# Perceiver kernel, opening: key projection in fp16 halves, a wait between two weight transfers, small tables issued later, softmax ahead of the natural tile

## The chip, the cores and the metric

One core of one Trainium2 chip runs the whole program. The metric is the device time of one execution in microseconds (us). The engines are called as the profile calls them: PE (TensorE matmuls), PEld (its weight loads), DVE (VectorE), ACT (ScalarE), POOL (GpSimd) and SP (SyncE, which here only issues DMAs). Each runs its own list of instructions in order, and semaphores tie the lists together.

## The reference, cut to what matters

```python
def _L0_xattn_ref(k, v, q, Wk, Wv, bv, Wq, bq, Wo, bo):      # k = v = ctx_1024 (1, 25088, 512), q = layernorm(x) (1, 256, 512)
    kp = jnp.einsum('bsd,ed->bse', k, Wk)
    vp = jnp.einsum('bsd,ed->bse', v, Wv) + bv
    qp = jnp.einsum('bsd,ed->bse', q, Wq) + bq
    scores = jnp.einsum('bqd,bkd->bqk', qp, kp) * (1.0 / jnp.sqrt(jnp.float32(kp.shape[-1])))
    probs = jax.nn.softmax(scores, axis=-1)
    ctx = jnp.einsum('bqk,bkd->bqd', probs, vp)
    return jnp.einsum('bqd,ed->bqe', ctx, Wo) + bo
x = x + _L0_xattn_ref(ctx_1024, ctx_1024, _layernorm(x), ...)
x = x + _L0_attn_ref(_layernorm(x), W1, W2, bias, table)      # x @ W1 + causal_conv_21_taps(x) @ W2 + bias
x = x + _L0_ffn_ref(_layernorm(x), ...)                       # 2 shared experts + 8 routed, top 2
```

256 tokens attend to 25,088 context rows. The change touches only the start of the first of the three lines.

## The kernel before

The keys are never projected. The projected queries (qpT, feature on partitions) are multiplied with Wk once instead, so that scores = qT^T x context^T. The context is read in 28 tiles of 896 rows (NG, GK), each twice from HBM: transposed (rawT, 1792 KB) for the scores and natural (rawN, 1792 KB) for the values. fp16 matmuls work on pairs of halves: ACT rounds to fp16 (hi_t, hi_n: cTh, cNh), DVE subtracts for the rest (lo_t, lo_n: cTl, cNl), and PE adds three products, high by high, high by low and low by high. The two small projections of the opening (project_t, line 1093) are plain fp32.

**Opening.** SP issues, all at once and in this order: x (two halves), the query weights wts[:, 0], the key weights wts[:, 1], seven small tensors (bq, bv, the tap table, the router and three rows spread over all partitions: bo, bias, ebias), then rawT of tiles 0 and 1 and rawN of tile 0 (lines 328 to 355). DVE and ACT normalize x, PE transposes it, and xnT goes back to SBUF. PE then multiplies xnT with the query weights (bank 6), DVE (line 780) and ACT (line 514) add bq, PE multiplies with the key weights (bank 4). ACT rounds to qTh (line 521) and DVE makes qTl (line 786). In the same lists ACT and DVE split rawT of tile 0 ahead of qTh and qTl, and rawT of tile 1 behind them.

**First tile.** ACT then splits rawN of tile 0 (four hi_n, line 488) and only then takes the two softmaxes (line 497: a factor alpha; line 500: ph, the exponentials in fp16; line 503: prob, the same in fp32 with their sum). DVE goes, for each half b of the tokens, reference_max (lines 740 to 746), two lo_n (line 734), prob_lo (line 751, waits for prob).

**Windows.** Window n (1 to 27) does the scores of tile n and the values of tile n-1, on PE in the order scores(n, 0), values(n-1, 0), scores(n, 1), values(n-1, 1). At its head PE waits until cTh and cTl of tile n are whole; ACT and DVE make them in window n-1, so DVE's window holds four lo_t, four lo_n, two reference_max, two prob_lo, two accumulate (lines 758, 765) and, in windows 1 to 8, one square_lo (line 801), the split of half a weight matrix that is needed after the loop. SP turns ph and pl by DMA transposes (pTh, pTl, lines 366 and 368), and in the same list issues the loads of later tiles. In the opening, `load_n(1, 1)` waits for s_res, since its slot still holds x; `turn(0, 0)`, the first transposes, stands right behind it in SP's list.

**POOL** waits for all seven small tensors, adds bo to x (line 444), and then builds 49 diagonal matrices for the convolution, three instructions each (lines 452, 455, 457): 35 (EARLY) at once, the others after the attention.

After the loop come the value and output projections, the mixer and the experts. The change touches nothing there but counts of semaphores.

The order of everything is written out by hand; there is no planner. The lines that pin it are:

```python
            for dst, src in small:
                sp.dma_start(dst, src).then_inc(s_small, 16)
...
            sp.wait_ge(s_res, TB)
            load_n(1, 1)
            turn(0, 0)
...
            pool.wait_ge(s_small, 16 * 7)
...
                pe.wait_ge(s_exp, 2 * n + b - 1)
                scores(n, par, b)
                values(n - 1, 1 - par, b)
```

## Time and profile before

| what | value |
|---|---|
| median of 3 runs | 856.18 us (853.49 to 858.0) |
| the profiled execution | 855.5 us, its span 853.6 us |
| PE busy | 829.3 us, 97% |
| DVE, ACT, POOL busy | 676.0, 490.1, 122.2 us |
| granted TensorE clock, mean | 0.995 of full speed |
| DMA | 199.82 MB, mean 234 GB/s |

The span runs from the first to the last instruction of the profiled execution; 1.9 us of its time lie around the span. Busy time of PE is that of pipelined instructions, so a share of 97% does not mean 97% of peak. A row of the timeline gives start, duration, engine, line, operation, what is written and read, the count of merged instructions, and in brackets the idle time before it and what ended that.

### The profile page before, as it was taken

What the parts mean: (1) busy time and instruction counts of PE and PEld (TensorE: products, weight loads), DVE (VectorE), ACT (ScalarE), POOL (GpSimd) and SP (SyncE); (2) the same over time, 40 slices, a digit from 0 to 9 for tenths busy, and PEclk for the clock granted to TensorE, in tenths of its full rate; (3) what the DMA queues carried; (4) which work ended last, traced back from release to release, by engine and by line L of the source; (5) the groups of instructions that cost most, each with busy time, mean ns of one, the idle gap of its engine ahead of it and who ended that gap; (6) DMA issues with size and microseconds to landing.
All of it is one profiled execution on the core that took longest, in us unless ns stands there. A gap on an engine that the chain in (4) does not pass through costs nothing.

```text
span 853.6 us, 12684 instructions
## 1 busy us (share of the span) xinstructions
PE 829.3 (97%) x4664; PEld 462.0 (54%) x4664; DVE 676.0 (79%) x982; ACT 490.1 (57%) x667; POOL 122.2 (14%) x170
## 2 busy tenths in 40 slices
PE   8999999999999999999999999997999999999997
PEld 7544444444444444444444444564777777755553
DVE  3888888888887887878878875697888757689993
...
GB/s 319 295 277 281 267 296 289 261 250 244 291 291 239 244 257 284 268 237 222 243 275 276 258 146 58 205 1 91 303 272 251 168 198 244 159 267 338 340 132 25
DMA packets 123702, 199.82 MB, mean 234 GB/s; under 512 B 106768, under 2 KB 106768, under 8 KB 108560
## 3 DMA queue, kind: packets, MB, share of 16 engines
...
## 4 chain that ended last, share of the span: by engine, by line
PE 79%; DVE 8%; ACT 4%; issue 3%; POOL 3%; DMA 2%; POOLq 0%; SPq 0%; DVEq 0%; ACTq 0%
PE ps L1104 25%; PE ps L1134 24%; PE ps L1270 11%; PE ps L1286 6%; PE ps L1361 5%; PE ps L1378 3%; DVE cTl L729 2%; PE ps L1093 2%; ACT prob L503 1%; DVE cNl L734 1%; DVE cm L740 1%; DMA wts<-wmats_dram 1%; POOL pl L457 1%; DVE wl L838 1%; ACT ph L500 1%
## 5 line engine op out<-in xcount | busy, mean ns | idle before, releaser
L838 DVE SCALAR_TENSOR_TENSOR wl<-wraw,wh 128x2048 f16<-128x2048 f32 (+1 forms) x63 | 134.8, 2152 | 26.9 <-ACT wh L567 26.9
L1134 PE MATMUL ps<-cNh,pTh 128*128 128x512 f16 x392 | 148.6, 379 | 0.6 <-DMA pTl<-pl 0.6
L1134 PE MATMUL ps<-cNh,pTl 128*128 128x512 f16 x392 | 148.6, 379 | 0.0
L1134 PE MATMUL ps<-cNl,pTh 128*128 128x512 f16 x392 | 148.6, 379 | 0.0
L734 DVE TENSOR_TENSOR cNl<-rawN,cNh 128x1024 f16<-128x1024 f32 x112 | 122.0, 1091 | 0.1
L497 ACT ACTIVATE alpha<-dm 128x1 f32<-128x1 f32 x56 | 11.4, 203 | 192.2 <-DVE dm L746 192.2
L729 DVE TENSOR_TENSOR cTl<-rawT,cTh 128x896 f16<-128x896 f32 x112 | 118.5, 1100 | 3.6 <-ACT cTh L484 3.5
L567 ACT ACTIVATE wh<-wraw 128x2048 f16<-128x2048 f32 x60 | 113.2, 1902 | 12.0 <-PE ps L1134 10.0
L751 DVE TENSOR_TENSOR pl<-prob,ph 128x896 f16<-128x896 f32 x56 | 61.4, 1096 | 71.9 <-ACT prob L503 71.9
L452 POOL TENSOR_SCALAR dtap<-ident,table_sb 128x128 f32<-128x128 f32 x49 | 41.1, 839 | 434.9 <-DMA pTl<-pl 430.3
L488 ACT ACTIVATE cNh<-rawN 128x1024 f16<-128x1024 f32 x112 | 99.6, 941 | 0.9 <-PE ps L1134 0.9
L484 ACT ACTIVATE cTh<-rawT 128x896 f16<-128x896 f32 x112 | 99.7, 944 | 0.0
L1104 PE MATMUL ps<-cTh,qTh 128*128 128x448 f16 x448 | 94.1, 353 | 3.8 <-ACT prob L503 1.7
L1104 PE MATMUL ps<-cTh,qTl 128*128 128x448 f16 x448 | 93.9, 352 | 0.0
L1104 PE MATMUL ps<-cTl,qTh 128*128 128x448 f16 x448 | 93.9, 352 | 0.0
L1104 PEld LDWEIGHTS ps<-cTh,qTh 128*128 128x128 f16 x448 | 43.1, 98 | 49.7 <-issue 7.6
L740 DVE TENSOR_REDUCE cm<-ps 128x1 f32<-128x896 f32 x56 | 60.8, 1085 | 11.4 <-PE ps L1104 11.3
L1104 PEld LDWEIGHTS ps<-cTh,qTl 128*128 128x128 f16 x448 | 43.8, 98 | 40.9
L1104 PEld LDWEIGHTS ps<-cTl,qTh 128*128 128x128 f16 x448 | 43.8, 98 | 40.9
L1134 PEld LDWEIGHTS ps<-cNh,pTh 128*128 128x128 f16 x392 | 38.4, 98 | 46.3 <-issue 1.8
L1134 PEld LDWEIGHTS ps<-cNh,pTl 128*128 128x128 f16 x392 | 38.4, 98 | 46.3
L1134 PEld LDWEIGHTS ps<-cNl,pTh 128*128 128x128 f16 x392 | 38.4, 98 | 44.5
...
## 6 DMA issues: line engine op xcount, KB each, us to landing
wraw<-wexp_dram SPq DMA_DIRECT2D x60, 1024.0 KB, 6.3
rawT<-ctx_t_dram SPq DMA_DIRECT2D x28, 1792.0 KB, 7.6
rawN<-ctx_nat_dram SPq DMA_DIRECT2D x28, 1792.0 KB, 11.6
...
wts<-wmats_dram SPq DMA_DIRECT2D x2, 1024.0 KB, 9.0
pTh<-ph SPq DMA_TRANSPOSE x56, 3.0
pTl<-pl SPq DMA_TRANSPOSE x56, 3.4
...
```

Source lines behind the costliest of these rows:

```text
L484: nc.scalar.activation(cTh[:, par, c], rawT[:, par, c], ACT.Copy).then_inc(s_hiT, 1)
L488: nc.scalar.activation(cNh[:, par, a:b], rawN[:, par, a:b], ACT.Copy).then_inc(s_hiN, 1)
L567: nc.scalar.activation(wh[:, par, k], landing[k], ACT.Copy, scale=WSC).then_inc(s_whi, 1)
L729: V.tensor_tensor(cTl[:, par, c], rawT[:, par, c], cTh[:, par, c], ALU.subtract).then_inc(s_loT, 1)
L734: V.tensor_tensor(cNl[:, par, a:b], rawN[:, par, a:b], cNh[:, par, a:b], ALU.subtract).then_inc(s_loN, 1)
L740: V.tensor_reduce(cm[:, b:b + 1], psS[:, 2 * b:2 * b + 2, 0:HALF], AX.XY, ALU.max).then_inc(s_cm, 1)
L751: V.tensor_tensor(pl[:, b], prob[:, b], ph[:, b], ALU.subtract).then_inc(s_pl, 1)
L838: last = V.scalar_tensor_tensor(wl[:, par, k, a:b], landing[k][:, a:b], WSC, wh[:, par, k, a:b], ALU.mult, ALU.subtract)
L1104: last = mm(psS[:, 2 * b + h, 0:HALF], q[:, c, b * P:(b + 1) * P], k[:, par, c, h * HALF:(h + 1) * HALF], start=(c == 0 and q is qTh and k ...
L1134: last = mm(psO[:, b, :], p[:, t, b * P:(b + 1) * P], k[:, par, t], start=(t == 0 and p is pTh and k is cNh), stop=(t == KT - 1 and p is pTl))
L1270: last = mm(ps[:, b % 4, m * TOK:(m + 1) * TOK], w13(w, par, m)[:, c, b * P:(b + 1) * P], xt[:, c], start=(c == 0 and w is wh and xt is xT ...
L1286: last = mm(ps[:, 4 + q, :], h[:, b % 4, q * P:(q + 1) * P], w2(w, par)[:, b], start=(b == 0 and h is hh and w is wh), stop=(b == HB - 1 a ...
```

## The change

- The key projection (project_k in place of the second project_t) works on fp16 halves. ACT makes the high half of the key weights (wkh, times 64, two instructions), DVE the low half (wkl, two instructions), both stored where the square of the value weights comes later. ACT evicts the projected queries with bq to fp16 (qph, four instructions), DVE the remainder (qpl, four instructions, in place of two adds to fp32). PE does 48 fp16 matmuls of 128x256 instead of 16 in fp32 (32 records of the profile). The factor 64 is taken out where qTh and qTl are evicted.
- SP waits until the query weights have landed before it issues the key weights; the three context tiles come right behind, and the small tensors behind those.
- bq is issued by ACT's own list at its start, on a semaphore of its own; the small ones are now six.
- POOL's diagonals wait for s_S, the end of the first scores, as well.
- ACT takes softmax(0, 0, 0) ahead of the four hi_n of tile 0 and softmax(0, 0, 1) behind them. DVE does prob_lo(0, 0) right behind the first reference_max, and then two lo_n, the second reference_max, two lo_n, prob_lo(0, 1).
- In the first scores PE waits for cTl only before the products that read it.

Left out of the diff below: the declarations of the five new semaphores, and seven places after the loop where counts of s_ev and s_eva are lower by one.

```diff
--- before.py
+++ after.py
@@ -192,7 +192,8 @@
         xn = prob[:, :, 0:D]
         x_sb = rawN[:, 1, 4:6, :]
         xnT = rawN[:, 1, 0:2, :].rearrange("p a (b t) -> p (a b) t", t=TOK)
-        qpT = rawN[:, 1, 2:4, :].rearrange("p a (b t) -> p (a b) t", t=TOK)
+        qp16 = rawN[:, 1, 2:4, :].rearrange("p a n -> p (a n)").bitcast(F16).rearrange("p (s c t) -> p s c t", s=2, t=TOK)
+        qph, qpl = qp16[:, 0], qp16[:, 1]
 
         late_h = ph[:].rearrange("p b k -> p (b k)").rearrange("p (n k) -> p n k", k=P)
         late_l = pl[:].rearrange("p b k -> p (b k)").rearrange("p (n k) -> p n k", k=P)
...
@@ -329,30 +335,31 @@
             for b in range(TB):
                 sp.dma_start(x_sb[:, b], tok_view(x)[:, b]).then_inc(s_x[b], 16)
             sp.dma_start(wts[:, 0], wmats[0]).then_inc(s_wq, 16)
+            sp.wait_ge(s_wq, 16)
             sp.dma_start(wts[:, 1], wmats[1]).then_inc(s_wk, 16)
-            small = [(bq_sb[:], bq), (bv_sb[:], bv), (table_sb[:], table), (router_sb[:], router),
+
+            def load_t(g, slot):
+                sp.dma_start(rawT[:, slot], ctx_t[g]).then_inc(s_rawT[slot], 16)
+
...
+            load_t(0, 0)
+            load_t(1, 1)
+            load_n(0, 0)
+            small = [(bv_sb[:], bv), (table_sb[:], table), (router_sb[:], router),
                      (bo_b[:], bo.partition_broadcast(P)), (bias_b[:], bias.partition_broadcast(P)),
                      (ebias_b[:], ebias.partition_broadcast(P))]
             for dst, src in small:
                 sp.dma_start(dst, src).then_inc(s_small, 16)
-
...
 
             def load_square(k):
                 need(sp, s_sql, k)
@@ -439,9 +446,10 @@
             nc.gpsimd.tensor_copy(ident16[:], ident[:]).then_inc(s_iota, 1)
             for b in range(TB):
                 pool.wait_ge(s_x[b], 16)
-            pool.wait_ge(s_small, 16 * 7)
+            pool.wait_ge(s_small, 16 * 6)
             for b in range(TB):
                 nc.gpsimd.tensor_tensor(x1[:, b], x_sb[:, b], bo_b[:], ALU.add).then_inc(s_res, 1)
+            pool.wait_ge(s_S, 1)
             for n, (c, j) in enumerate(PE_TAPS):
                 if n == EARLY:
                     for b in range(TB):
@@ -504,29 +512,36 @@
                                      bias=nb[:, par, b:b + 1], scale=SC,
                                      accum_out=rs[:, par, b:b + 1]).then_inc(s_exp, 1)
 
+            act.dma_start(bq_sb[:], bq).then_inc(s_bq, 16)
             root(0)
             root(1)
             act.wait_ge(s_pe, 2)
             nc.scalar.activation(xnT[:, 2:4], cols(4)[:, 2:4], ACT.Copy).then_inc(s_eva, 1)
-            act.wait_ge(s_small, 16 * 7)
-            act.wait_ge(s_pe, 4)
-            for c in (2, 3):
-                last = nc.scalar.activation(qpT[:, c], cols(6)[:, c], ACT.Identity, bias=bq_sb[:, c:c + 1])
-            last.then_inc(s_eva, 1)
+            act.wait_ge(s_bq, 16)
+            act.wait_ge(s_wk, 16)
+            wkh, wkl = square(2)
+            for h in range(2):
+                nc.scalar.activation(wkh[:, 2 * h:2 * h + 2], wts[:, 1, 2 * h:2 * h + 2], ACT.Copy, scale=WSC)\
+                    .then_inc(s_wkh, 1)
+            for h in range(2):
+                act.wait_ge(s_pe, 3 + h)
+                for c in (2 * h, 2 * h + 1):
+                    nc.scalar.activation(qph[:, c], cols(6)[:, c], ACT.Identity, bias=bq_sb[:, c:c + 1]).then_inc(s_qph, 1)
             landed(s_rawT, 0, 0)
             for c in range(DC):
                 hi_t(0, 0, c)
             for h in range(2):
                 act.wait_ge(s_pe, 5 + h)
-                nc.scalar.activation(qTh[:, 2 * h:2 * h + 2], cols(4)[:, 2 * h:2 * h + 2], ACT.Copy).then_inc(s_qh, 1)
+                nc.scalar.activation(qTh[:, 2 * h:2 * h + 2], cols(4)[:, 2 * h:2 * h + 2], ACT.Copy, scale=1.0 / WSC)\
+                    .then_inc(s_qh, 1)
             landed(s_rawT, 1, 1)
             for c in range(DC):
                 hi_t(1, 1, c)
+            softmax(0, 0, 0)
             landed(s_rawN, 0, 0)
             for j in range(PAIRS):
                 hi_n(0, j)
-            for b in range(TB):
-                softmax(0, 0, b)
+            softmax(0, 0, 1)
 
             def square_hi(k):
                 if k < 4:
@@ -774,25 +789,33 @@
             norm(0, x_sb, xn, lambda b: dve.wait_ge(s_x[b], 16))
             dve.wait_ge(s_pe, 1)
             V.tensor_copy(xnT[:, 0:2], cols(4)[:, 0:2]).then_inc(s_ev, 1)
-            dve.wait_ge(s_small, 16 * 7)
-            dve.wait_ge(s_pe, 3)
-            for c in (0, 1):
-                last = V.tensor_scalar(qpT[:, c], cols(6)[:, c], bq_sb[:, c:c + 1], None, ALU.add)
-            last.then_inc(s_ev, 1)
+            wkh, wkl = square(2)
+            for h in range(2):
+                dve.wait_ge(s_wkh, h + 1)
+                V.scalar_tensor_tensor(wkl[:, 2 * h:2 * h + 2], wts[:, 1, 2 * h:2 * h + 2], WSC, wkh[:, 2 * h:2 * h + 2],
+                                       ALU.mult, ALU.subtract).then_inc(s_wkl, 1)
+            dve.wait_ge(s_bq, 16)
+            for c in range(DC):
+                dve.wait_ge(s_qph, 2 * (c // 2) + 2)
+                V.scalar_tensor_tensor(qpl[:, c], cols(6)[:, c], bq_sb[:, c:c + 1], qph[:, c], ALU.add, ALU.subtract)\
+                    .then_inc(s_qpl, 1)
             for c in range(DC):
                 lo_t(0, 0, c)
             for h in range(2):
                 dve.wait_ge(s_qh, h + 1)
-                V.tensor_tensor(qTl[:, 2 * h:2 * h + 2], cols(4)[:, 2 * h:2 * h + 2], qTh[:, 2 * h:2 * h + 2],
-                                ALU.subtract).then_inc(s_ql, 1)
+                V.scalar_tensor_tensor(qTl[:, 2 * h:2 * h + 2], cols(4)[:, 2 * h:2 * h + 2], 1.0 / WSC,
+                                       qTh[:, 2 * h:2 * h + 2], ALU.mult, ALU.subtract).then_inc(s_ql, 1)
             for c in range(DC):
                 lo_t(1, 1, c)
             dve.wait_ge(s_init, 3)
-            for b in range(TB):
-                reference_max(0, 0, b)
-                for j in (2 * b, 2 * b + 1):
-                    lo_n(0, 0, j)
-                prob_lo(0, b)
+            reference_max(0, 0, 0)
+            prob_lo(0, 0)
+            for j in (0, 1):
+                lo_n(0, 0, j)
+            reference_max(0, 0, 1)
+            for j in (2, 3):
+                lo_n(0, 0, j)
+            prob_lo(0, 1)
 
             def square_lo(k):
                 dve.wait_ge(s_sqh, k + 1)
...
@@ -1083,20 +1106,52 @@
                         if b == TB - 1 and c % 2 == 1:
                             last.then_inc(s_pe, 1)
 
-            def project_t(bank, w, src):
+            def project_q():
 
 
                 for o, cs in ((0, (0, 1)), (2, (0, 1)), (0, (2, 3)), (1, range(DC)), (2, (2, 3)), (3, range(DC))):
                     for c in cs:
                         if o == 0 and c % 2 == 0:
-                            pe.wait_ge(s_ev if c == 0 else s_eva, w + 1)
-                        last = mm(cols(bank)[:, o], wts[:, w, c, o * P:(o + 1) * P], src[:, c],
+                            pe.wait_ge(s_ev if c == 0 else s_eva, 1)
+                        last = mm(cols(6)[:, o], wts[:, 0, c, o * P:(o + 1) * P], xnT[:, c],
                                   start=(c == 0), stop=(c == DC - 1))
                     if o % 2 == 1:
                         last.then_inc(s_pe, 1)
 
+            def project_k():
+
+                hi, lo = square(2)
+
+                def hi_part(o, cs):
+                    for c in cs:
+                        for w in (hi, lo):
+                            mm(cols(4)[:, o], w[:, c, o * P:(o + 1) * P], qph[:, c], start=(c == 0 and w is hi), stop=False)
+
+                def lo_part(o):
+                    for c in range(DC):
+                        if o == 0:
+                            pe.wait_ge(s_qpl, c + 1)
+                        last = mm(cols(4)[:, o], hi[:, c, o * P:(o + 1) * P], qpl[:, c], start=False, stop=(c == DC - 1))
+                    return last
+
+                pe.wait_ge(s_wkl, 2)
+                pe.wait_ge(s_qph, 2)
+                hi_part(0, (0, 1))
+                hi_part(2, (0, 1))
+                pe.wait_ge(s_qph, 4)
+                hi_part(0, (2, 3))
+                lo_part(0)
+                hi_part(1, range(DC))
+                lo_part(1).then_inc(s_pe, 1)
+                hi_part(2, (2, 3))
+                lo_part(2)
+                hi_part(3, range(DC))
+                lo_part(3).then_inc(s_pe, 1)
+
             def scores(n, par, b, first=False):
                 for q, k in ((qTh, cTh), (qTh, cTl), (qTl, cTh)):
+                    if first and k is cTl:
+                        pe.wait_ge(s_loT, 4)
                     for c in range(DC):
                         if first and k is cTh and c % 2 == 0:
                             pe.wait_ge(s_qh if q is qTh else s_ql, c // 2 + 1)
@@ -1115,11 +1170,9 @@
             keep_warm(11, 0)
             transpose_rows(4, xn, s_norm, 0)
             pe.wait_ge(s_wq, 16)
-            project_t(6, 0, xnT)
-            pe.wait_ge(s_wk, 16)
-            project_t(4, 1, qpT)
+            project_q()
+            project_k()
             pe.wait_ge(s_hiT, 4)
-            pe.wait_ge(s_loT, 4)
             for b in range(TB):
                 scores(0, 0, b, first=(b == 0))
 
```

## Rows read from the trace of the kernel before

**Rows 1.** The page, part 1: busy time, share of the span and instructions of each engine.
```profile
PE 829.3 (97%) x4664; PEld 462.0 (54%) x4664; DVE 676.0 (79%) x982; ACT 490.1 (57%) x667; POOL 122.2 (14%) x170
```
**Rows 2.** Waits of PE from 33 to 205 us: total, times, longest, in us.
```profile
PE ps L1104 <- DVE cTl L729: 1.7, 2, 0.9
PE ps L1134 <- DMA pTl<-pl: 0.6, 1, 0.6
```

**Rows 3.** Timeline of DVE: first cTl of windows 2, 3, 5 and 6.
```profile
61.39 2.23 DVE L729 TENSOR_TENSOR cTl<-rawT,cTh 128x896 f16<-128x896 f32 x2
80.97 2.23 DVE L729 TENSOR_TENSOR cTl<-rawT,cTh 128x896 f16<-128x896 f32 x2
...
119.17 2.08 DVE L729 TENSOR_TENSOR cTl<-rawT,cTh 128x896 f16<-128x896 f32 x2
...
137.54 2.08 DVE L729 TENSOR_TENSOR cTl<-rawT,cTh 128x896 f16<-128x896 f32 x2
```

**Rows 4.** Timeline of POOL: the add of bo, and its last work before the loop's end.
```profile
15.36 2.49 POOL L444 TENSOR_TENSOR x<-rawN,bo_b 128x512 f32<-128x512 f32 x2 [12.77 <-DMA ebias_b<-ebias_dram]
...
104.24 0.43 POOL L457 TENSOR_TENSOR diagl<-dtap,diagh 128x128 f16<-128x128 f32 x1
```

**Rows 5.** Groups of DVE from 40 to 104 us: busy, mean ns, idle before.
```profile
L729 DVE TENSOR_TENSOR cTl<-rawT,cTh 128x896 f16<-128x896 f32 x14 | 15.9, 1175 | 0.0
...
L751 DVE TENSOR_TENSOR pl<-prob,ph 128x896 f16<-128x896 f32 x7 | 7.6, 1092 | 8.1 <-ACT prob L503 8.1
```

**Rows 6.** Groups of DVE from 105 to 185 us, the same columns.
```profile
L729 DVE TENSOR_TENSOR cTl<-rawT,cTh 128x896 f16<-128x896 f32 x18 | 18.8, 1082 | 0.0
L751 DVE TENSOR_TENSOR pl<-prob,ph 128x896 f16<-128x896 f32 x9 | 9.8, 1092 | 11.3 <-ACT prob L503 11.3
```

**Rows 7.** Chain of waits up to 27 us: start, us, what.
```profile
1.71 7.97 DMA wts<-wmats_dram
...
9.73 15.65 PE ps L1093 x64
```

**Rows 8.** Timeline of the opening, all engines.
```profile
2.18 0.43 SPq L332 DMA_DIRECT2D wts<-wmats_dram  x1
...
7.48 0.60 ACT L510 ACTIVATE rawN<-ps 128x512 f32<-128x512 f32 x1 [1.83 <-PE ps L1081]
...
15.98 0.88 DVE L780 TENSOR_SCALAR rawN<-ps,bq_sb 128x256 f32<-128x256 f32 x2 [8.02 <-PE ps L1093]
...
19.37 3.47 ACT L484 ACTIVATE cTh<-rawT 128x896 f16<-128x896 f32 x4
...
20.36 4.28 DVE L729 TENSOR_TENSOR cTl<-rawT,cTh 128x896 f16<-128x896 f32 x4 [3.50 <-ACT cTh L484]
```

**Rows 9.** DMA issues singly, us to landing: key weights at 2.2 us.
```profile
wts<-wmats_dram SPq DMA_DIRECT2D x1, 1024.0 KB, 10.0
```

**Rows 10.** DMA issues with nothing queued ahead: an expert piece at 674 us, rawT at 61 us.
```profile
wraw<-wexp_dram SPq DMA_DIRECT2D x1, 1024.0 KB, 4.8
...
rawT<-ctx_t_dram SPq DMA_DIRECT2D x1, 1792.0 KB, 7.7
```

**Rows 11.** Timeline of PE: fp16 matmuls of 128x256 on PE.
```profile
545.14 1.04 PE L1175 MATMUL ps<-t1h,wts 128*128 128x256 f16 x8
```

**Rows 12.** Timeline of DVE and ACT, from the queries' halves to window 1.
```profile
26.03 0.69 DVE L786 TENSOR_TENSOR qTl<-ps,qTh 128x512 f16<-128x512 f32 x1 [0.79 <-ACT qTh L521]
...
32.73 1.28 ACT L497 ACT_TABLE_LOAD   x1
...
32.79 2.58 DVE L734 TENSOR_TENSOR cNl<-rawN,cNh 128x1024 f16<-128x1024 f32 x2
...
36.14 1.29 DVE L751 TENSOR_TENSOR pl<-prob,ph 128x896 f16<-128x896 f32 x1 [0.77 <-ACT prob L503]
...
38.94 1.91 DVE L734 TENSOR_TENSOR cNl<-rawN,cNh 128x1024 f16<-128x1024 f32 x2
...
41.17 1.09 DVE L751 TENSOR_TENSOR pl<-prob,ph 128x896 f16<-128x896 f32 x1 [0.33 <-ACT prob L503]
```

27 lines of the change are left out of this document (16 added, 11 removed).

## The prediction, made before any run of the change

> **What bounds the kernel now.** I began with the waits of PE after the opening [rows 2]. Between 33 and 205 us PE waits 1.7 us in two waits for cTl (DVE, line 729) and 0.6 us for a turned pTl. So at the heads of windows 4 and 5 it is DVE that PE waits for, although PE is busy 97% of the span [rows 1]. The second view is DVE's timeline, the first cTl of a window [rows 3]: from window 2 to 3 it takes 19.58 us, from 5 to 6 18.37 us. What ended in between is the diagonals of POOL, the last at 104.67 us [rows 4]. The groups of DVE show where the 1.2 us lie: one cTl takes 1175 ns on average while POOL works [rows 5] and 1082 ns afterwards [rows 6]. DVE is therefore the pace-maker from tile 0 until its squares end with window 8, and what counts of the opening is when DVE reaches window 1, and how long POOL slows it; not when PE is done.
>
> The third view is the chain of the opening [rows 7]: the query weights land at 9.68, PE works to 25.38. It names PE, but next to it ACT starts splitting tile 0 at 19.37, and DVE follows at 20.36 [rows 8] and is then busy nearly without a gap to window 1, at 42.2 [rows 12]. POOL's wait shows that the last small tensor landed just before 15.36 [rows 4]; the key weights landed at 2.18 + 10.0 = 12.2 [rows 8, 9]. The transfers thus land in the order of issue, small ones in 3.1 us, tile 0 in the 4.2 us up to some 19.4, and each further tile takes as long.
>
> **Query weights.** Both ends for their landing W: with nothing behind them, 1.71 + 4.8 = 6.5, by an expert piece of the same 1024 KB [rows 7, 10]; as before, 9.7. I take the middle, 8.2, since their 8.0 us from issue to landing are partly the sharing with the key weights, and the trace does not show how large a part.
>
> **Key weights and what lies behind them in SP's list.** Issued at W + 0.1, landed 4.8 us later [rows 10], at 13.1. The other end is the start of rawT into a queue that has only transposes: 7.7 us for a transfer of 4.2, or 3.5 before the data, against 2.4 for the piece; that adds 1.1. Then tile 0 lands at 17.3, tile 1 at 21.5, the natural tile at 25.7, the small tensors at 28.8. The Trainium skill (DMA: Bandwidth & Descriptors, Anatomy of one DMA) gives about 2.0 us fixed per transfer, most of it completion. By it the new wait exposes one such fixed part, and the key weights would land at an estimated 8.3 + 2.0 + 2.4 = 12.7; it speaks against the edit, as the rows do with their 2.4.
>
> **Splits and key projection.** ACT makes wkh in two steps of 1.0 us (its cTh of 896 columns take 0.87 each [rows 8]): 14.1, 15.1. DVE makes wkl in two of 1.3 (a cTl takes 1175 ns under POOL for 896 columns [rows 5], so 1.34 for these 1024 and somewhat less without): 15.4, 16.7. The query projection runs as before, 7.8 us (half of 15.65 [rows 7]), from 8.2 to 16.0; qph is out by 16.9, two by two. qpl takes four times 0.44, by the adds of line 780 [rows 8], and ends at 18.45. PE has 48 matmuls at 0.11 us (eight in 1.04, the last one's drain included [rows 11]), 5.3 us for 7.8: it starts at 16.7, waits for the last qpl, and ends at 22.1 where it ended at 25.4. These 3.3 us are the largest gain in the change, but DVE's list gets only the wait for the second qTh of them. That the first scores wait for cTl only before its products starts PE a little sooner still, and DVE has no use for that either.
>
> **DVE's start on tile 0, T.** The latest of the last qpl (18.45) and ACT's first cTh (17.3 + 0.95 = 18.25): T = 18.45, before 20.36, 1.9 earlier. With W = 6.5 it is 17.7, as PE cannot start before xnT at 8.1 [rows 8] (then 15.9, 16.8, 17.7). With W = 9.7 it is 19.95, and with the slow start of the transfer 21.05.
>
> **From T to window 1.** Before it took 21.84 us (20.36 to 42.2). Off: the wait for the second qTh, 0.94 (0.79 in the row and 0.15 behind it [rows 12]), because the key projection ends while DVE still makes cTl. Off: POOL's drag, as its diagonals now start behind the small tensors and the add of bo, 28.8 + 2.5 = 31.3 [rows 4]. The drag is (19.58 - 18.37) / 19.58 = 6.2% [rows 3], so 0.8 of the 1.3 us. On: the first exponentials are exposed. DVE now has nothing between the first reference_max and prob_lo(0, 0). From the maximum to prob takes ACT 2.15 us, by the second softmax (38.98 to 41.14 [rows 12]); before, two cNl lay beside it (2.5 us from 32.79) and the idle time was 0.77. Costs 1.4. The table load of 1.28 us, which lay in the old wait, now falls into ACT's idle time while DVE finishes cTl, and costs nothing; were that cover gone, 1.3. ACT's four cNh lie beside prob_lo. Sum 21.84 - 0.94 - 0.8 + 1.4 = 21.5. DVE reaches window 1 at 39.95, 2.3 earlier.
>
> **POOL.** Its 35 diagonals take 86.8 us (17.85 to 104.67), now from 31.3 to 118.1. Within the windows DVE shares with them 78.1 us instead of 62.5: 15.6 x 6.2% = 1.0 us given back. What POOL slows is uneven: L751 (pl, two inputs in SBUF) takes 1092 ns with POOL and 1092 without [rows 5, 6], while L729, also with two inputs in SBUF, loses 93 ns. The Trainium skill (GPSIMD Engine Reference, Key points) says that POOL's interface is shared with VectorE and contends with instructions of two SBUF inputs; for L729 the trace agrees, for L751 it doesn't, and with L751 slowed alike the loss would be an estimated 0.15 larger.
>
> **Queues and waits.** SP's wait for s_res, with the add of bo behind the small tensors, holds load_n(1, 1) and the first transposes to 31.3. pl(0, 0) started 6.0 us before window 1 [rows 12]; with two more cNl behind it, it now starts 8.5 before, at 31.4, and ph is ready at some 30.3, so the transposes lose 1 us that nobody needs. The load lands fourth in the queue, behind the small tensors (28.8) and tile 2 (33.0), at 37.2, and the turned pl behind it near 38.8. The last cNl comes 1.35 before window 1 (40.85 against 42.2), now at 38.6. values(0, 0), which wait for both, start near 38.8 instead of 40.85, 2.0 sooner; so PE comes to window 4 about as much earlier as DVE does, and DVE still decides there. POOL's wait for the first scores ends long before 31.3 and costs nothing; ACT issues bq while it is idle (it waits for the statistics), and the tables have no other reader this early.
>
> **Sum.** -2.3 + 1.0 = -1.3 us, on the profiled execution 855.5 - 1.3 = 854.2. That one is 0.7 below the median of 856.18, so the median becomes **854.9**.
>
> **Rivals.**
> 1. The query weights land no sooner (the change doesn't do what its wait is for). W = 9.7: T = 19.95, gain 0.4 + 0.34 - 1.0 = -0.25: 856.4. For: 8.0 us were needed though only the key weights shared; against: a lone piece takes 4.8. Chance 0.22.
> 2. Slower: the key weights wait for the query weights and then start slowly, so that wkl and qpl hold DVE. W = 9.7 and 1.1 more: T = 21.05, gain -0.7 + 0.34 - 1.0, so 1.35 later: 857.5. It decides as soon as the key weights land after 14.4. For: rawT at 61 us; against: the piece at 674 us. Chance 0.15.
> 3. Faster: DVE is not the pace-maker once the opening is shorter, and PE's gain passes through: 2.0 at values(0, 0), 0.6 and 1.7 of [rows 2] gone, 4.3: 851.9. For: PE is at 97%; against: PE waited for cTl at two heads of windows, and nothing in the change shortens DVE's work in a window. Chance 0.08.
> The forecast itself has 0.55 and spans 854.2 (W = 6.5, 2.0 gained) to 856.
>
> **Range and chances.** The cases but the third lie between 854.2 and 857.5, and runs of the same kernel scattered over 853.49 to 858.0, so 852.5 to 858.2. 0.5% (4.3 us) is about what a measurement of this kernel can tell from no change. Half of rival 3 and a little scatter: faster 0.06; slower by that much needs a stall that I have not found: 0.03; the rest 0.91.
>
> **What would show it.** Right: first cTl near 18.5 and window 1's near 40; PE's matmuls of the key projection in some 5.5 us, with a wait for qpl; POOL's last diagonal near 118; DVE's cycle 19.6 up to window 4 or 5 and PE waiting for cTl at heads of windows. Wrong: key weights after 14.4; no slower cycle while POOL works; a PE without any wait for cTl; a granted clock below 1.0 between 17 and 30 us, which would stretch the first scores.

## The result, and the profile after

The changed kernel takes 859.36 us (median of 7 runs, 858.51 to 860.25); the kernel before, on the same chip, 855.55 (7 runs, 853.49 to 858.0). The ratio is 1.0045, with a 95% interval of 1.0034 to 1.0057: the change costs 3.8 us, where 854.9 was forecast and a gain of 1.3. The profiled execution took 859.7 us; its span is 858.0 against 853.6, the mean granted clock 0.992 against 0.995.

The page of the kernel after, part 1, and the first group of part 5 (busy, mean ns, idle before and what ended it); the first line answers to [rows 1]:
```profile
PE 828.4 (97%) x4680; PEld 461.4 (54%) x4680; DVE 680.4 (79%) x986; ACT 492.6 (57%) x671; POOL 120.8 (14%) x170
...
L1187 PE MATMUL ps<-cNh,pTh 128*128 128x512 f16 x392 | 149.8, 382 | 9.4 <-DMA pTl<-pl 9.4
```
PE is busy for as long as before, and one wait of 9.4 us stands beside its costliest group. The waits of PE from 22 to 205 us show it alone, where before there were small waits for cTl and pTl [rows 2], and one for the first softmax ahead of window 1, which is not among the rows there. The wait after, and below it that one of the kernel before (33 to 205 us):
```profile
PE ps L1187 <- DMA pTl<-pl: 9.4, 1, 9.4
```
```profile
PE ps L1104 <- ACT prob L503: 1.7, 1, 1.7
```
So the question is who made the turned pl late. The timeline of PE, after (start, us, what, idle before):
```profile
9.17 7.17 PE L1116 MATMUL ps<-rawN,wts 128*128 128x256 f32 x32 [1.11 <-DMA wts<-wmats_dram]
17.58 1.49 PE L1128 MATMUL ps<-rawN,wts 128*128 128x256 f16 x12 [1.24 <-ACT rawN L529]
...
22.39 0.60 PE L1134 MATMUL ps<-rawN,wts 128*128 128x256 f16 x4
...
32.31 1.67 PE L1159 MATMUL ps<-cTh,qTh 128*128 128x448 f16 x8
...
46.45 0.59 PE L1187 MATMUL ps<-cNh,pTh 128*128 128x512 f16 x1 [9.44 <-DMA pTl<-pl]
46.83 0.63 PE L1187 MATMUL ps<-cNl,pTh 128*128 128x512 f16 x1
...
52.21 0.38 PE L1187 MATMUL ps<-cNh,pTl 128*128 128x512 f16 x1
...
53.72 1.68 PE L1159 MATMUL ps<-cTh,qTh 128*128 128x448 f16 x8
```
What to see: the key projection does end early, at 23.0 (25.4 before [rows 7]), and window 1 starts on PE at 32.31, 3.95 us before the 36.26 of the kernel before: 2.4 us are the key projection's, and the wait of 1.7 us for the softmax is gone. All of that and more is lost at values(0, 0), which starts at 46.45 instead of 40.95. And up to 52 us the matmuls come every 0.43 us instead of 0.216. The table by stages (busy time of PE, PEld, DVE, ACT, POOL, granted clock, DMA share, GB/s) says why:
```profile
30.00:42.00 12.00, 6.88 (x36) 3.19 (x34) 9.45 (x11) 8.56 (x14) 9.73 (x9) 0.99 0.75 268
42.00:52.00 10.00, 5.55 (x14) 2.01 (x15) 7.31 (x11) 6.92 (x10) 9.01 (x13) 0.50 1.17 273
52.00:62.00 10.00, 10.00 (x51) 4.85 (x50) 6.37 (x9) 2.85 (x6) 8.61 (x18) 1.00 0.95 287
```
After the first 4.8 us of idleness (from 37.0) the granted clock falls at 41.8 to 0.50 of full speed, the lower of its two levels (1.2 GHz), and stays there for 10.2 us. The 21 products of values(0, 0) take 7.27 us from first to next instead of 4.53. So the second scores of window 1 start at 53.72 instead of 45.48: 5.50 of it by the later start, 2.74 by the clock, 8.2 in all.

The queue of SP shows the way there. SP's timeline, and below it DMA issues singly with the us to landing:
```profile
1.73 0.42 SPq L337 DMA_DIRECT2D wts<-wmats_dram  x1
9.14 0.33 SPq L339 DMA_DIRECT2D wts<-wmats_dram  x1
...
23.44 0.33 SPq L342 DMA_DIRECT2D rawT<-ctx_t_dram  x1
35.21 0.33 SPq L345 DMA_DIRECT2D rawN<-ctx_nat_dram  x1
35.59 2.24 SPq L373 DMA_TRANSPOSE pTh<-ph  x1
37.89 2.94 SPq L375 DMA_TRANSPOSE pTl<-pl  x1
```
```profile
rawN<-ctx_nat_dram SPq DMA_DIRECT2D x1, 1792.0 KB, 8.6
pTh<-ph SPq DMA_TRANSPOSE x1, 9.9
pTl<-pl SPq DMA_TRANSPOSE x1, 8.4
```
Of the small tensors, bo, issued at 12.66:
```profile
bo_b<-bo_dram SPq DMA_DIRECT2D x1, 256.0 KB, 16.2
```
SP stood for 11.4 us at the wait for s_res (until 35.21). It is POOL's add that releases it. Timeline of POOL, DVE and ACT, after:
```profile
31.78 3.35 POOL L451 TENSOR_TENSOR x<-rawN,bo_b 128x512 f32<-128x512 f32 x2 [29.20 <-DMA ebias_b<-ebias_dram]
```
```profile
19.25 4.10 DVE L744 TENSOR_TENSOR cTl<-rawT,cTh 128x896 f16<-128x896 f32 x4 [0.16 <-ACT cTh L492]
...
32.20 1.79 DVE L766 TENSOR_TENSOR pl<-prob,ph 128x896 f16<-128x896 f32 x1 [2.15 <-ACT prob L511]
33.92 3.43 DVE L749 TENSOR_TENSOR cNl<-rawN,cNh 128x1024 f16<-128x1024 f32 x2
...
42.01 2.18 DVE L744 TENSOR_TENSOR cTl<-rawT,cTh 128x896 f16<-128x896 f32 x2
...
53.92 0.75 DVE L780 SCALAR_TENSOR_TENSOR acc<-acc,alpha,ps 128x512 f32<-128x512 f32 x1 [2.82 <-PE ps L1187]
```
```profile
27.00 1.28 ACT L505 ACT_TABLE_LOAD   x1
...
43.80 2.00 ACT L496 ACTIVATE cNh<-rawN 128x1024 f16<-128x1024 f32 x2 [1.16 <-DMA rawN<-ctx_nat_dram]
```
bo lands at 28.9, but POOL waits for all six small tensors, and the last lands at 31.6: 2.7 us for tables that its add doesn't read. POOL adds bo until 35.1, SP issues load_n(1, 1) and right behind it the transposes. The queue has run dry by then: tile 2, issued at 23.44, counts as landed at 35.7, and from 34.9 to 36.1 us the DMA engines move nothing. The load lands at 43.8 and pTl, 37.89 + 8.4, at 46.3. DVE is no later than before at either end (first cTl at 19.25 and not 20.36, window 1 at 42.01 and not 42.2), and now it waits for PE (2.82 us at 53.92).

Behind 54 us PE wins some of it back: it is late by 8.24 us at 53.72, and by 4.56 at window 9 (189.81 against 185.25), as it now has work in hand and never waits for DVE. Of these 3.7 us, 2.5 are idle time that the kernel before had between 54 and 190 us; the other 1.2 the views don't place. At the end of the loop it is late by 4.35, and the tail is equal (314.1 us).

### The profile page after: what moved, and what is told of

It is laid out like the page before. It is cut to its first block, busy times and chain, and to the rows that moved or that the text cites. A ratio compares the mean times of both kernels' runs of the same rounds, so it can differ in the third digit from the quotient of the medians.

```text
span 858.0 us, 12724 instructions
## 1 busy us (share of the span) xinstructions
PE 828.4 (97%) x4680; PEld 461.4 (54%) x4680; DVE 680.4 (79%) x986; ACT 492.6 (57%) x671; POOL 120.8 (14%) x170
## 4 chain that ended last, share of the span: by engine, by line
PE 85%; DMA 5%; POOL 3%; issue 2%; DVE 2%; ACT 1%; SPq 1%; POOLq 0%; DVEq 0%
PE ps L1187 29%; PE ps L1159 28%; PE ps L1323 11%; PE ps L1339 6%; PE ps L1414 5%; PE ps L1431 3%; DMA ebias_b<-ebias_dram 2%; DMA pTl<-pl 1%; POOL pl L465 1%; DMA wts<-wmats_dram 1%; DVE wl L861 1%; POOL ph L463 1%; PE ps L1214 1%; POOL dtap L460 1%; PE ps L1215 1%
## 5 line engine op out<-in xcount | busy, mean ns | idle before, releaser
L505 ACT ACTIVATE alpha<-dm 128x1 f32<-128x1 f32 x56 | 11.4, 203 | 197.8 <-DVE dm L761 197.8
L460 POOL TENSOR_SCALAR dtap<-ident,table_sb 128x128 f32<-128x128 f32 x49 | 38.4, 784 | 424.3 <-DMA pTl<-pl 419.6
L1159 PEld LDWEIGHTS ps<-cTh,qTl 128*128 128x128 f16 x448 | 43.8, 98 | 40.9
L1159 PEld LDWEIGHTS ps<-cTl,qTh 128*128 128x128 f16 x448 | 43.8, 98 | 40.9
```

Of the source, the lines that this page charges most:

```text
L1159: last = mm(psS[:, 2 * b + h, 0:HALF], q[:, c, b * P:(b + 1) * P], k[:, par, c, h * HALF:(h + 1) * HALF], start=(c == 0 and q is qTh and k ...
```

## The experiments

Times of a batch are beside runs of the kernel before on the same chip (its medians 855.59, 854.64, 854.82 and 854.17 us, batch by batch); ratios are to it, with a 95% interval. The kernel after was not run again in these batches, so a difference to it is one of ratios to the kernel before: its own is 1.0045 [1.0034, 1.0057]. Ratio and medians can differ by as much as 1 us, and differences of that size say little. A part of the scatter goes with the clock: over 122 executions of the kernel before the mean granted clock of an execution is 0.992 to 0.998, and the time is lower by some 0.7 us for each 0.001 more of it (correlation -0.78). Times inside an execution are from one profiled execution of each kernel. Q names the theory of the held queue (s_res, load_n(1, 1), transposes), V that of DVE's own path.

### First batch: which edit makes the stall

**turn_first**: the kernel after, with the first transposes ahead of the load.
```diff
-            sp.wait_ge(s_res, TB)
-            load_n(1, 1)
             turn(0, 0)
+            sp.wait_ge(s_res, TB)
+            load_n(1, 1)
```


> The changed kernel (859.4), with one swap in SP's list: the transposes of tile 0, turn(0, 0), stand ahead of the wait for s_res and load_n(1, 1). Theory Q (queue): what costs is PE's wait of 9.4 us for pTl at values(0, 0), since the load of the second natural tile, held until the late small tensors, lands ahead of the transposes. Then pTl lands near 38.5, values(0, 0) start with the last cNl near 40.7, the wait is under 0.5 us, the clock does not fall, and the time is 856.5 (855.5 to 857.5): DVE reaches window 1 at 42 as in the kernel before, and has 1 us more of POOL. Theory V (vector): the exposed exponentials and the longer overlap with POOL cost the time on DVE; then the swap changes nothing, 859.4.

855.89 us, 1.0010 [0.9998, 1.0023]: less than the kernel after by 3.0 us in the ratios and 3.5 in the medians. PE, its first values:
```profile
37.90 0.59 PE L1187 MATMUL ps<-cNh,pTh 128*128 128x512 f16 x1 [2.57 <-issue]
```
They start 8.5 us earlier. The gain is smaller than that because load_n(1, 1) still lands at 41.7 and DVE reaches window 2 21.15 us after window 1 (19.2 in the kernel before); from there PE waits for cTl again, 3.3 us in four waits. Of Q's sentences one was wrong: the clock fell here too, for 3.4 us. The time is Q's (856.5 expected, 859.4 by V), and Q holds.

**bo_early**: bo comes by ACT's queue, so POOL's add no longer waits for the other small tensors.
```diff
             act.dma_start(bq_sb[:], bq).then_inc(s_bq, 16)
+            act.dma_start(bo_b[:], bo.partition_broadcast(P)).then_inc(s_bo, 16)
...
-            pool.wait_ge(s_small, 16 * 6)
+            pool.wait_ge(s_bo, 16)
...
             pool.wait_ge(s_S, 1)
+            pool.wait_ge(s_small, 16 * 5)
```


> The changed kernel with bo alone issued early, by ACT right behind bq, so that POOL's add and s_res are done before 15 us; the other small tensors stay last. Q: load_n(1, 1) is issued near 24.6, behind tile 2, and lands near 40; pTl behind it near 41.5; PE's wait at values(0, 0) falls from 9.4 to about 4.5 or less and the clock may still fall for a short while; 856.5 (855.5 to 858). The query weights land up to 0.6 us later, as 256 KB go beside them. V: nothing, 859.4.

856.89 us, 1.0018 [1.0008, 1.0028]. The load is issued at 27.3 and PE's stall is down to 2.2 us, but the second half of x landed at 6.4 instead of 4.2, with bo's transfer beside it on ACT's queue, and DVE's first cTl came at 21.9 and window 1 at 43.2. The clock stayed at full speed in the profiled execution (mean 0.998; the others of this kernel have 0.990 to 0.996). The stall goes, and DVE's path is 1 us later than in the kernel before.

**softmax_old**: the kernel after with the order of before in ACT (four hi_n, then both softmaxes) and DVE.

> The changed kernel with the old order of tile 0 on ACT and DVE (the four cNh ahead of both softmaxes, two cNl between each maximum and its subtraction). Q: s_res and load_n(1, 1) stay near 35, pTl near 46, so PE starts values(0, 0) at 46 to 46.5 all the same: 859.2 (within 0.7 of the changed kernel). V: the 1.4 us of exposed softmax come back: 858.0.

857.87 us, 1.0030 [1.0018, 1.0042]. PE's idle time is split in two and the half clock lasts only 3.4 us at each place (35.1 and 45.4 us):
```profile
PE ps L1184 <- DMA pTl<-pl: 4.6, 1, 4.6
PE ps L1156 <- ACT prob L511: 2.9, 1, 2.9
```
The number of V (858.0) was met, but the interval overlaps that of the kernel after, and the gain of 1.3 us in the ratios is not by V's mechanism alone. pTl still lands at 45.5, as Q says. DVE's way from first cTl to window 1 takes 21.5 us and not 22.76, yet PE's first values wait for pTl and not for DVE. The second scores of window 1 start at 51.71 and not 53.72: 0.8 us by the earlier values, and 1.2 by the clock, as the 21 products take 6.06 us and not 7.27.

**warm**: 44 fp32 matmuls whose result nobody reads ahead of values(0, 0), which keep the clock up through the stall.
```diff
-            def values(n, par, b):
+            def values(n, par, b, warm=0):
+                keep_warm(warm, 4)
```


> The changed kernel with 44 idle fp32 matmuls of 128x128 into a free bank while PE waits for pTl ahead of values(0, 0); nothing else waits for them (they end near 46.3). It separates the two halves of the stall: if the clock at half from 41.8 to 52.0 us costs what the 21 value matmuls show (7.43 for 4.70 us), the granted clock stays at 1.0 and the time falls by 2.5 to 2.8, to 856.8, as PE does not wait again afterwards in the changed kernel (unless DVE, which has then less time, becomes the limit: at least 1.5). If the half clock costs nothing in the end, 859.4.

858.46 us, 1.0040 [1.0026, 1.0055]. The clock stayed at 1.0 and the 21 products took 4.53 us again, but behind the filler values(0, 0) started only at 47.4, and scores(1, 1) at 51.95 instead of 53.72. By window 9 1.24 us were left (188.57 against 189.81). In the time it is 0.9 us in the medians and 0.4 in the ratios, with overlapping intervals, where at least 1.5 had been expected. So what the half clock was worth of the 3.8 us is at most some 1 us, and not told from nothing; a shorter filler was not tried.

### Second batch: the wait, the tables, the projection

**no_wq_wait**: the kernel after without SP's wait for the query weights.
```diff
             sp.dma_start(wts[:, 0], wmats[0]).then_inc(s_wq, 16)
-            sp.wait_ge(s_wq, 16)
             sp.dma_start(wts[:, 1], wmats[1]).then_inc(s_wk, 16)
```


> The changed kernel without SP's wait for the query weights. Q: the key weights land near 12.2 instead of 14, everything behind them in the list 1.5 to 2 earlier, also the small tensors (29.7), s_res (33.2), load_n(1, 1) (42) and pTl (44.5); PE's wait at values(0, 0) is still some 7.5 us, with the clock at half behind it: 857.7. If the wait was good for the opening (query weights at 7 to 9 instead of 9.7), DVE's start on tile 0 stays within 0.5 of the changed kernel's: no gain, 859.4.

854.34 us, 1.0001 [0.9990, 1.0013]: 3.8 us less than the kernel after would give in this batch, and 2 us more than Q expected. PE and DMA issues in the timeline of this run:
```profile
8.81 7.14 PE L1115 MATMUL ps<-rawN,wts 128*128 128x256 f32 x32 [0.66 <-DMA wts<-wmats_dram]
11.27 2.00 ACT L523 ACTIVATE wts<-wts 128x1024 f16<-128x1024 f32 x2 [2.48 <-DMA wts<-wmats_dram]
16.72 3.46 ACT L491 ACTIVATE cTh<-rawT 128x896 f16<-128x896 f32 x4
...
26.03 3.34 POOL L450 TENSOR_TENSOR x<-rawN,bo_b 128x512 f32<-128x512 f32 x2 [23.45 <-DMA ebias_b<-ebias_dram]
29.45 0.33 SPq L344 DMA_DIRECT2D rawN<-ctx_nat_dram  x1
...
40.54 0.38 PE L1186 MATMUL ps<-cNh,pTh 128*128 128x512 f16 x1 [3.85 <-DMA pTl<-pl]
```
The query weights land at 8.7, no later than with the wait (9.1). But their landing differs from execution to execution: in the seven profiled executions with the wait they land between 7.0 and 9.6 us (median 8.8), in the eleven without it between 8.6 and 10.1 (median 9.6). The key weights land at 11.2 instead of 14.0, tile 0 at 15.5 instead of 18.3, the last small tensor at 25.9 instead of 31.6. With it everything that hung on s_res moves by 5.8 us, from 35.2 to 29.45. So the wait may bring the query weights some 0.8 us sooner, which these few executions don't settle; it puts the key weights 2.8 us later, and the end of the list 5.7. With what is left, a wait of PE of 3.85 us for pTl and 3.4 us of half clock, the time still equals that of the kernel before: the second scores of window 1 start at 46.76, 1.3 later than in the kernel before, and window 9 at 183.62, 1.6 sooner.

**tables_first**: the kernel after with the small tensors ahead of the tiles, still with the wait.

> The changed kernel with the six small tensors ahead of the three tiles, as in the kernel before, but still behind the wait for the query weights. Q: s_res is done near 20, load_n(1, 1) no longer holds the transposes; but the tiles land 3 us later (rawT of tile 0 at 21.4), DVE starts on it at 22.4 and reaches window 1 at 44, 1.8 later than the kernel before; no half clock: 857.2. V: 859.4 + 2, since DVE is later still.

858.51 us, 1.0045 [1.0029, 1.0061]. pTl is late no more (0.8 us), but tile 0 lands at 21.6, the first cTl comes at 22.6 and window 1 at 43.9, all as Q said; the time is still 2 us above Q's. PE waits 3.0 us for the second qTh in the first scores and 1.8 for a cNl, and the clock is at half from 25.2 to 28.7 us; how much of the 2 us each is was not tested. So the order of the tables alone is not the cause either. With the wait in place, either the tiles or the tables are late.

**bo_third**: bo by SP right behind the key weights, with the wait; POOL's waits as in bo_early.

> The changed kernel with one tensor moved: bo is issued by SP right behind the key weights, ahead of the tiles; POOL adds it at once, and waits for the other small tensors before its diagonals. Q (the load held by s_res stands ahead of the transposes): s_res is done near 17 to 20, load_n(1, 1) is issued near 24.5 behind tile 2, lands near 38; pTl near 39.5; values(0, 0) start with the last cNl near 40, no half clock; DVE reaches window 1 near 40 to 41 and has all of POOL's work to about 118 beside it: 854.3 (853 to 855.5), that is faster than the changed kernel by 5 and 1 faster than the kernel before. V (vector alone): 859.4.

856.39 us, 1.0015 [1.0004, 1.0027]: 1.8 us slower than the kernel before in the medians, where 1 faster was expected. POOL's add fell on wkl: it took 3.79 us at 15.5, PE waited 2.28 for wkl, the first cTl came at 20.7 and window 1 at 42.7. The add is not free wherever it is put: this is what the last batch tested.

**keyproj_only**: the fp16 key projection alone; the order of transfers, POOL's start and the softmaxes as before.

> One part of the change alone: the key projection in fp16 halves (with bq on ACT's list). The order of SP's list, POOL's start and the order of the first softmax are those of the kernel before. Both theories: DVE starts on tile 0 with the landing of rawT as before (near 20.3), loses its 0.94 us wait for the second qTh, and reaches window 1 near 41.3; PE never waits for a transposed tile by more than 0.6: 854.8 (the kernel before less 0.8). A third, that the projection itself costs (its splits keep DVE or ACT from tile 0), would give 856.5 or more.

853.99 us, 0.9991 [0.9981, 1.0002]: a hit within its interval, which holds no change as well. The first cTl comes at 19.45, window 1 at 41.0 and window 9 at 184.6, 0.7 sooner. PE gets there by a path of its own: it now waits 3.4 us for the first softmax, and the clock is at half from 34.0 to 40.9 us. The first products of window 1, which take 1.67 us in the kernel before:
```profile
35.22 3.15 PE L1154 MATMUL ps<-cTh,qTh 128*128 128x448 f16 x8 [3.41 <-ACT prob L509]
```
The second scores start at 47.05, 1.6 later than in the kernel before, and still window 9 comes sooner, as DVE does. So what the shorter projection saves on PE becomes idle time there, as the softmax comes hardly sooner.

### Third batch: without the wait

**no_wait_bo**: no wait, and bo between rawT of tile 1 and the natural tile.

> The changed kernel without SP's wait for the query weights, and with bo issued between the second transposed tile and the natural one, so that POOL's add starts near 21 instead of 26 and s_res no longer holds load_n(1, 1) and the transposes. Theory Q (both the wait for the query weights and the held load cost, the second only while PE stalls on it): load_n(1, 1) issued near 24, landed near 35, pTl near 36.5; PE starts values(0, 0) with the last cNl near 37.8 and not at 40.5; from window 4 on DVE is the limit, window 9 at 182.5 to 183.6 where the kernel without the wait has 183.6: ratio to the kernel before 0.998 to 1.000. If PE's stall in the kernel without the wait (3.85 us at values(0, 0)) still reached the end, 2.5 us faster than that one: 0.997.

854.16 us, 0.9996 [0.9983, 1.0010]. In the profiled execution two cTl beside the add took 2.17 and 2.16 us; that execution took 857.88 us, the second slowest of 11, and its trace is not that of the median.

**no_wait_turn**: no wait, and the transposes ahead of the load.

> The changed kernel without SP's wait for the query weights, and with the transposes of tile 0 ahead of the wait for s_res. The transposes go to the queue at 31 and 33 and land by 36; load_n(1, 1) is issued near 34.5 instead of 29.5 and lands near 42, and ACT, at window 1's cNh near 40.5, waits for it. Theory Q: PE's stall at values(0, 0) goes, but the late natural tile costs DVE's window 1 about 1.5 us, as the same swap with the wait did (window 1 took 21.2 us instead of 19.2): ratio 1.000 to 1.002, no better than without the swap.

857.13 us, 1.0025 [1.0013, 1.0038], slower than expected. Without the wait the transposes are late by less (PE waits 3.85 us for them in no_wq_wait, whose time equals that of the kernel before), and holding the load for them puts it at 38.4, landed at 47.0 (this profiled execution, 860.09 us, was the slowest of 12, with the query weights at 10.0). DVE goes from window 1 to 2 in 21.3 us, and PE waits 3.9 us for cTl. The edit that helped the kernel after harms here: one list can hold only one of the two back.

**no_wait_old_softmax**: no wait, and the softmaxes in the order of before.

> The changed kernel without SP's wait for the query weights and with the old order of tile 0's softmax. Beside the kernel that only lacks the wait it gives the price of the new order with little stall about. By the prediction's step the new order costs DVE 1.4 us between T and window 1 (2.15 us idle for 0.77): this one is 1.4 faster than without the wait alone (ratio 0.9985). If the table load, which falls back into the softmax, and DVE's two cNl under the wait make up for it (with the wait in place both orders took 21.5 and 22.0 us from T to window 1), the two are within 0.5 us: 1.000.

853.74 us, 0.9979 [0.9968, 0.9990]: faster than both kernels, than the one before by 1.1 us in the medians and 1.8 by the ratio. To no_wq_wait, which differs by the order of the softmaxes alone, it is 1.9 us in the ratios, nearly what the prediction's 1.4 for the new order would give. But the intervals touch, the two ran on different chips, and the traces can't be set side by side, as the query weights land at 10.1 us here and at 8.7 there.

**pool_cut**: the kernel before, in which the first 35 diagonals have only 4 of their 128 columns made (the convolution so lacks most of those taps), to take POOL's work out of DVE's windows.

> The kernel before with nearly all of POOL's work beside the attention left out: the first 35 diagonals are made in 4 of their 128 columns only, over a matrix of zeros that POOL writes at 3 us, so the convolution lacks most of those taps. It measures what POOL's diagonals cost DVE. By the prediction's 6.2% (DVE's window 19.58 us with them, 18.37 without) DVE's windows 1 to 4 shrink to 18.4, the first to 17.9 or so, DVE gains 5.2 us by window 5, and PE, whose own chain allows about 4.5, becomes the limit: 851.5 (ratio 0.995). If DVE is not the pace-maker (rival 3 of the prediction), under 1 us.

855.09 us, 1.0005 [0.9996, 1.0014], but not a clean test. POOL's zeros, written early, stood in the way of DVE's normalization: PE idled 4.5 us at the transposes and the first cTl came 2.7 us later. DVE's windows did run in 18.4 us from window 2 on. Repeated below.

### Fourth batch: POOL's price, and the best order

**pool_cut2**: as pool_cut (most of 35 taps missing), with the zeros written while DVE is idle.
```diff
+                w = 4 if n < EARLY else P
-                nc.gpsimd.tensor_scalar(dtap[:], ident[:], ...)
+                nc.gpsimd.tensor_scalar(dtap[:, 0:w], ident[:, 0:w], ...)
```


> The kernel before with POOL's first 35 diagonals made in 4 of their 128 columns, over zeros that POOL writes between 8 and 13 us, when DVE is idle; the convolution lacks most of those taps. By the prediction's 6.2%, as the first try's windows (18.4 us each) already read: DVE gains some 1.2 in the opening, 1.2 in each of windows 1 to 3 and 0.3 in window 4, and PE (whose own chain allows about 4.5 from window 1 on) is the limit: 851.3, ratio 0.995 (0.994 to 0.997). If only PE's chain counts, 0.999 or more.

850.64 us, 0.9968 [0.9954, 0.9981]. First cTl of windows 1 to 5, single rows of DVE's timeline:
```profile
42.15 2.09 DVE L735 TENSOR_TENSOR cTl<-rawT,cTh 128x896 f16<-128x896 f32 x2
...
61.34 2.09 DVE L735 TENSOR_TENSOR cTl<-rawT,cTh 128x896 f16<-128x896 f32 x2
...
79.81 2.08 DVE L735 TENSOR_TENSOR cTl<-rawT,cTh 128x896 f16<-128x896 f32 x2
...
98.19 2.09 DVE L735 TENSOR_TENSOR cTl<-rawT,cTh 128x896 f16<-128x896 f32 x2
...
116.57 2.09 DVE L735 TENSOR_TENSOR cTl<-rawT,cTh 128x896 f16<-128x896 f32 x2
```
Window 2 takes 18.47 us instead of 19.58 [rows 3], and DVE is at window 5 2.6 us sooner; PE waits for no cTl and is at window 9 2.6 us sooner (182.67). So DVE sets the pace of windows 2 to 4, and POOL's diagonals cost it 2.6 us there, as [rows 5, 6] say. Window 1 shows nothing of it: 19.19 us here and 19.2 before.

**add_beside**: the kernel before, with the add of bo held until DVE's first cTl is done.
```diff
             pool.wait_ge(s_small, 16 * 7)
+            pool.wait_ge(s_loT, 1)
```


> The kernel before with one wait more: POOL adds bo only once DVE has made its first cTl of tile 0 (near 21.5 instead of 15.4), and its diagonals follow. If the add holds DVE (two-input fp32 on POOL beside two-input work on DVE), two of DVE's cTl near 22 to 24 take 2.1 us instead of 1.1, DVE reaches window 1 some 1.5 to 2 later (43.9), the diagonals end near 110 (5 us more of 6.2%, 0.3), and the time is 857.3, ratio 1.002. If it doesn't, window 1 stays at 42.2 or earlier (fewer diagonals beside the opening) and the ratio is 1.000.

857.16 us, 1.0048 [1.0032, 1.0063]: 3.0 us in the medians and 4.1 in the ratio, more than expected. POOL and DVE:
```profile
21.78 4.03 POOL L445 TENSOR_TENSOR x<-rawN,bo_b 128x512 f32<-128x512 f32 x2 [19.20 <-DVE cTl L730]
```
```profile
20.51 6.25 DVE L730 TENSOR_TENSOR cTl<-rawT,cTh 128x896 f16<-128x896 f32 x4 [3.41 <-ACT cTh L485]
```
The add takes 4.0 us instead of 2.49 [rows 4], and the four cTl beside it 6.25 instead of 4.10: two of them 2.17 and 2.15 each. The Trainium skill (GPSIMD Engine Reference, Key points) says that POOL contends with DVE instructions of two SBUF inputs. For the add and cTl this run agrees. For pl the traces disagree among themselves: in the kernel after it took 1.79 us beside the add, in warm 1.20 beside the same add, where it began 0.56 us later, and beside the diagonals 1092 ns [rows 5]. The diagonals moved 10 us later as well, to 114.7, so DVE's window 4 took 19.15 us and not 18.62. The profiled execution was the fastest of the six (856.36); in it 1.1 us had gone at window 9, and where the rest lies stays open.

**best_new**: no wait, bo between the two weight transfers (so that the add falls on a DVE that is idle), new order of softmaxes. POOL's waits are as in bo_early.
```diff
             sp.dma_start(wts[:, 0], wmats[0]).then_inc(s_wq, 16)
-            sp.wait_ge(s_wq, 16)
+            sp.dma_start(bo_b[:], bo.partition_broadcast(P)).then_inc(s_bo, 16)
             sp.dma_start(wts[:, 1], wmats[1]).then_inc(s_wk, 16)
```


> The changed kernel without SP's wait for the query weights, and with bo issued between the query and the key weights, so that POOL adds it near 10 to 13, while DVE has nothing to do. load_n(1, 1) is then issued right behind tile 2 near 24 and nothing holds the transposes. Theory Q with the add counted: no stall of PE at values(0, 0) beyond 1 us, DVE's start on tile 0 near 18.3 to 20 (it goes with the landing of the weights), window 1 near 21.5 later, DVE the limit from window 4 on: ratio to the kernel before 0.9975 (0.996 to 0.999). If neither the hold nor the add matters any more, the same as without the wait alone: 1.000.

852.87 us, 0.9986 [0.9972, 0.9999]. POOL, SP and PE:
```profile
10.45 2.49 POOL L452 TENSOR_TENSOR x<-rawN,bo_b 128x512 f32<-128x512 f32 x2 [7.88 <-DMA bo_b<-bo_dram]
```
```profile
23.98 0.33 SPq L346 DMA_DIRECT2D rawN<-ctx_nat_dram  x1
```
```profile
38.85 0.38 PE L1189 MATMUL ps<-cNh,pTh 128*128 128x512 f16 x1 [2.21 <-DVE cNl L751]
```
The add takes its 2.49 us alone, the load goes out right behind tile 2, and values(0, 0) wait for DVE's last cNl only. The clock is at half from 39.6 to 43.0 us. Both weights, bo and tile 0 are there by 17.1.

**best_old**: the same, with the softmaxes in the order of before.

> As best_new, with the old order of tile 0's softmax. By the prediction's step (the new order exposes 1.4 us on DVE) it is 1.4 us faster than best_new (ratio lower by 0.0016). By what the traces with a stall showed (T to window 1 in 21.5 us for either order) the two are equal within 0.0006.

853.16 us, 0.9989 [0.9975, 1.0003]. From the first cTl to window 1 DVE takes 22.0 us here and 21.3 in best_new; the times are equal within their intervals, and so is no_wait_old_softmax. Which of the three is best the runs don't tell; that some kernel without the wait beats the kernel before rests on three intervals, two of which leave 1 out, and that all three beat the kernel after is plain.

## Why the prediction was wrong

The step that failed is **"Queues and waits"**, and with it the assumption in **"Key weights and what lies behind them"** that a later end of the list of transfers costs little. The chain was the right one: last small tensor, add of bo, s_res, load_n(1, 1), transposes, values(0, 0). Its sizes were not.

- Last small tensor: 28.8 forecast, 31.6 measured. 0.9 of it is W. The rest is the natural tile, which landed at 28.3, 5.7 us behind tile 1 (22.55) and not 4.2; tile 2, issued at 23.4, is in the queue with it.
- Add of bo: 2.5, taken from a POOL that worked alone [rows 4]; 3.35 beside DVE. s_res at 35.1 instead of 31.3.
- load_n(1, 1): 6 us to landing forecast, 8.6 measured. I let it queue behind tile 2; but tile 2 landed at 35.7, just as the load was issued, and so the load, like rawT in [rows 10] with 7.7, was a start of its own.
- Transposes behind it: I gave pTl 1.6 us behind the load, and it took 2.5. Landed at 46.3 instead of 38.8.

Sum: values(0, 0) at 46.45 and not at 38.8, 5.5 us later than before and not 2.0 sooner. "The transposes lose 1 us that nobody needs" was the sentence that should have been tested with every term at its long end. With the long ends that stood in the prediction (W = 9.7, 1.1 for a slow start, 7.7 for the load) pTl lands at an estimated 28.8 + 1.5 + 1.1 + 2.5 + 7.7 + 1.6 = 43.2, 2.3 us behind the 40.95 of the kernel before. The two ends of the range had been formed for W and DVE's path alone, not for this chain; that is why the range stopped at 858.2. A slower result by a stall had a chance of 0.03.

**DVE's path missed too.** Window 1 came at 42.01 and not at 39.95: 0.8 by T (19.25), which goes with W, and 1.26 on the way from T (22.76 us and not 21.5). There pl (1.79) and the cNl behind it (2.29) ran beside the add of bo, 1.8 us more than the same two took in best_new. The prediction had the add of a POOL that worked alone, both for its own length and for what it does to DVE. The gain of DVE at window 1, 2.3 us in the forecast, is 0.2 in this trace, and it owes nothing to the stall, which comes behind.

**Omitted: the clock.** I asked whether the granted clock would fall between 17 and 30 us. It fell between 41.8 and 52.0, because of the stall; 2.7 us on PE, of which warm gives back at most 0.9 in the time, not told from nothing.

**Right for the sum, but not the price of the order.** "On: the first exponentials are exposed. Costs 1.4": the new order leaves DVE idle for 2.15 us at the first prob, as forecast, where the kernel before has 0.77 [rows 12]. But that is no price of the order in the new kernel. Once DVE starts earlier, the old order leaves it idle longer, because ACT is at its four hi_n when the maximum is ready. The first pl in best_old (old order) and in best_new:
```profile
33.86 1.09 DVE L768 TENSOR_TENSOR pl<-prob,ph 128x896 f16<-128x896 f32 x1 [2.95 <-ACT prob L513]
```
```profile
31.83 1.09 DVE L768 TENSOR_TENSOR pl<-prob,ph 128x896 f16<-128x896 f32 x1 [2.15 <-ACT prob L513]
```
From first cTl to window 1 DVE takes 22.0 us in the one and 21.3 in the other, and the times are equal. Where the load is held, the old order is ahead: by 1.3 us in the ratios with the wait (softmax_old), by 1.9 without it (no_wait_old_softmax). In those two the first pl comes later, and the add of bo falls elsewhere in DVE's list; what each makes of the difference was not tested.

**Right in the main.** The key projection takes 5.4 us (17.58 to 23.0; 5.3 forecast); the wait for the last qpl that was to lie inside does not show, as PE waits ahead of it, 1.24 us, and comes to the last qpl, ready at 19.1, only at some 19.2. T came at 19.25, about 18.45 and the 0.9 by which W was late; what it waited for last, by 0.16 us, was ACT's first cTh and not qpl. The table load cost nothing. The key weights took 4.85 us from issue (4.9); they landed at 13.99. By the fixed 2.0 us of the Trainium skill (DMA: Bandwidth & Descriptors, Anatomy of one DMA), which that section gives for transfers issued by GpSimd, it would have been an estimated 13.6; these are issued by SP. POOL's diagonals ended at 119.7 (118.1), and DVE's cycle was 19.56 us in windows 2 and 3, 19.2 in window 4, then 18.4. pool_cut2 shows the drag, and DVE as the pace-maker of the kernel before. But it was not that of the kernel after, where PE waits for no cTl, one of the prediction's own signs of being wrong: a stall of 9.4 us on PE gives DVE a lead, and then PE sets the time. Two readings of the kernel before were too short. The waits of PE left out the 1.7 us for the softmax. And the groups of DVE don't place the 1.2 us of a window: 93 ns on each of four cTl is 0.4 of it.

**The rivals.** The first had the premise nearly right (the query weights landed at 9.13 here, and over all traces perhaps 0.8 sooner with the wait than without), but its price of 0.2 us left out what stands behind the key weights; no_wq_wait puts the price of the wait in this order at 3.8. The second did not occur: the key weights landed before 14.4. The third's sentence, that PE's gain would pass through, fails in keyproj_only and best_new, whose time changes by 0.7 to 1.3. The slower result came by a mechanism that was named, and was put aside as "1 us that nobody needs".

**Left open.** Whether the wait brings the query weights sooner at all: they land between 7.0 (turn_first) and 9.6 us with it and between 8.6 and 10.1 without, and no run tells what sets this. The 1.2 us that PE wins back beyond its idle time. Most of add_beside's loss. What the order of the softmaxes is worth when the load is held.
